# A four-layer sequence kernel: the last tile's downward products in reversed order with two score units between them, a finer wait for the values, and a bank of its own for the last expert

## The chip, the cores and the metric

The kernel runs on one core of one Trainium2 chip. The metric is device microseconds of one execution. Five engines work side by side and are tied by semaphores: TensorE (PE in the rows; its weight loads have a row of their own, PEld), VectorE (DVE), ScalarE (ACT), GpSimd (POOL) and SyncE (SP), which here issues DMAs.

## The reference

Four sequences (B = 4) of 512 tokens with 128 features pass four blocks, each closed by a residual sum and a layer norm. Cut to what matters:

```python
x = layernorm(x + attn0(x))   # 16 query heads of 8, 4 key/value heads, causal softmax, layer norm and Wo inside
x = layernorm(x + experts(x)) # gate over 4 usable experts, the best two mixed with weights cw
x = layernorm(x + attn1(x))   # one head, queries and keys of 64, causal softmax
x = layernorm(x + ffn1(x))    # 128 -> 512 -> 128 with a sine in between

def experts(x):
    h = silu(x @ w1[e]) * (x @ w3[e])     # 704 hidden features for each expert e
    y = h @ w2[e]                         # "down": 704 -> 128
    return sum_e cw[:, e] * y[e]
```

## The kernel before

The kernel works sequence by sequence; a sequence is called an element b, of four 128-token tiles t. Two elements overlap: while element b is in its first attention ("front"), element b - 1 is carried through the down products, the second norm, the second attention and the last block ("back"). The order on every engine is written out by hand; each engine runs its own list in order, and each wait is a semaphore count. No scheduler moves anything.

**The seam.** At the start of an element b ≥ 1, TensorE computes rough scores for the row maxima (`scores_for_max`) and, between them, the down products of element b - 1 (`experts_down`, L1231). The down work is cut into 32 pieces of three matmuls: piece n belongs to tile n // 8, expert n // 2 % 4, half n % 2. Pieces 0 to 20 lie between the scores; at piece 24 `transpose_max` puts the maxima into rows, ScalarE copies them out (`max_rows`, L761), and SyncE sends them by six small DMAs (L492) into `q_head` (three, semaphore `m_in[0]`) and `q_rest` (three, `m_in[1]`). Pieces 24 to 31 are tile 3, experts 0 to 3 in turn. Each fp32 matmul of a piece has two rows in the trace, so the 24 matmuls of pieces 24 to 31 are 48 rows there.

**The units.** After piece 31 come the 20 exact units (`exact_unit`, L1120): a unit fills two PSUM banks with scores, ScalarE takes their exponentials (`exps`, L763) into `probs`, and TensorE multiplies them by the values (`values`, L1151, in rows L1173). Unit n ≥ 2 waits for the exponentials of unit n - 2, whose banks it takes. `values` of step 0 stands behind unit 3, that of step 1 behind unit 5; `project1` of element b - 1 (L1250, its transposes L1255) behind unit 6. The tile `probs` is a part of `hidT`, the experts' hidden features that the down products read: slot 9 - n of it lies on hidden tiles 18 - 2n and 19 - 2n. So the first exponentials wait for all down products (`pe_down`, L766). Hidden tiles 0 to 4 and half of 20 belong to expert 0, 5 to 9 to expert 1, 10 to 14 to expert 2, 15 to 19 to expert 3.

**VectorE at the seam.** `mix` (L1780) adds the four experts of a tile, weighted, from the tile's PSUM bank (`DOWN_BANKS` = 5, 6, 7, 4). `norm_x2` (L1796) mixes tiles 0 to 2, then tile 3, and runs the layer norm's four stages: statistics, their sum, the variance, and, when GpSimd has given the root (L625), the scaling (L1619, `dve_x2`), for which `project1` waits. Then `uT_out(b, 0)` (L1687) copies the result of values step 0. The values of tile 0 go to bank 7 (where tile 2's down products lay) and those of tile 1 to bank 4 (tile 3's). The semaphore `dve_y2` is 2b - 1 when element b - 1 has three tiles mixed, 2b when it has four.

**The tail.** After the last element its back part runs alone, in two halves of two tiles. The 32 pieces (loop at L1547) have transposes and projections of the first half between them (`TAIL_SOONER`: `scores1` of group 0 after piece 29). VectorE mixes tile after tile (`tail_mix`, L2045): in order `maximum1(LAST, 0)`, `tail_mix(3)`, the statistics of the second half, `attend1(LAST, 0)` (L1841, reads the product of `values1`), `tail_x2(1)`. `keep_clock` (L1055) issues matmuls whose result nobody reads.

## Time and profile before

| | |
|---|---|
| median of 3 runs | 508.33 us (506.93 to 508.87) |
| profiled execution, its own time | 507.63 us |
| its span, first to last instruction | 505.9 us (1.7 us lie around it) |
| PE busy | 477.3 us (94%) |
| DVE / ACT / POOL busy | 351.7 / 244.0 / 86.5 us |
| mean granted TensorE clock | 0.989 |
| chain that ended last: PE / DVE / ACT | 70% / 16% / 6% of the span |

All terms below are worked out inside the profiled execution. It lies 0.7 us under the median of the runs, so a difference found in it is then taken off the median. In the timeline a row is: start in us, duration in us, engine, line, operation, output <- input, shape, count of instructions merged, and in brackets the idle time of the engine before it with what ended it. Of the seams there are three, at the starts of elements 1, 2 and 3 (about 136, 250 and 364 us); the tail begins at about 449 us.

### The profile page before, as it was taken

To read this page: it belongs to the slowest core of one execution; us is meant where nothing else is said; L and a number is where in the kernel's file an instruction comes from. 1 tells how busy PE (TensorE), PEld (TensorE's weight loads), DVE (VectorE), ACT (ScalarE), POOL (GpSimd) and SP (SyncE) were. 2 spreads that over 40 slices of the span, in tenths; PEclk is the share of its full clock that TensorE was granted. 3 is DMA by queue.
4 is the path that set the end of the run, shared out by engine and by line. 5 is a ranking of instruction groups with operands and counts; after the bars stand their busy time and mean duration, and the time that the engine had idled before them with its cause. 6 is when DMAs were issued, how large, how long until landed. Compare 5 with 4: busy or idle time off the path is not lost.

```text
span 505.9 us, 8256 instructions
## 1 busy us (share of the span) xinstructions
PE 477.3 (94%) x3151; PEld 349.9 (69%) x3151; DVE 351.7 (70%) x883; ACT 244.0 (48%) x403; POOL 86.5 (17%) x135
## 2 busy tenths in 40 slices
PE   9879979999999999999999999999999799999985
PEld 6533338888844478889844478889844387899865
DVE  6558546469945688589945688589945668554677
ACT  5475855430068658430068658430068638530364
POOL 6385410000013130000013130000013110000111
PEclk9979999999999999999999999999999989999999
DMA  2910504300000014010000015000000000000000
GB/s 66 273 71 2 158 13 97 68 2 1 2 3 1 0 41 117 1 43 1 2 4 1 0 41 117 1 21 1 3 4 0 1 0 3 0 22 1 2 0 22
DMA packets 15899, 15.27 MB, mean 30 GB/s; under 512 B 4446, under 2 KB 14500, under 8 KB 15572
## 3 DMA queue, kind: packets, MB, share of 16 engines
q1 hardware_dynamic: 15316, 11.87, 9.5%
q0 software_dynamic: 544, 2.88, 1.6%
q8 instruction: 25, 0.41, 0.3%
q14 instruction: 14, 0.11, 0.1%
HBM read 11.73 MB, written 2.82 MB: 29 GB/s over the span
## 4 chain that ended last, share of the span: by engine, by line
PE 70%; DVE 16%; ACT 6%; issue 3%; POOL 2%; DMA 1%; SPq 0%; POOLq 0%; DVEq 0%; ACTq 0%
PE ps L1244 13%; PE ps L1030 8%; PE ps L1032 8%; PE ps L1031 8%; PE ps L1173 7%; DVE negmax L1668 6%; PE ps L1147 6%; PE ps L1076 5%; ACT hidT L773 3%; PE ps L1072 2%; PE ps L1336 2%; PE ps L1146 1%; POOL ln_s L625 1%; PE ps L1310 1%; DMA q_head<-mparts 1%
## 5 line engine op out<-in xcount | busy, mean ns | idle before, releaser
L1668 DVE TENSOR_REDUCE negmax<-ps 128x2 f32<-128x768 f32 (+3 forms) x88 | 96.6, 1125 | 18.1 <-PE ps L1076 16.8
L773 ACT ACTIVATE hidT<-ps 128x1024 f32<-128x1024 f32 x80 | 78.8, 1028 | 44.3 <-PE ps L1147 44.1
L1244 PE MATMUL ps<-down,hidT 128*128 128x128 f32 x768 | 97.7, 275 | 0.0
L1244 PEld LDWEIGHTS ps<-down,hidT 128*128 128x128 f32 x768 | 94.7, 191 | 1.5
L1776 DVE TENSOR_TENSOR hidT<-silu,ps 128x512 f32<-128x512 f32 x88 | 59.4, 685 | 38.6 <-PE ps L1032 31.8
L804 ACT ACTIVATE silu<-ps 128x512 f32<-128x512 f32 x88 | 52.3, 598 | 54.1 <-PE ps L1032 53.9
L625 POOL TENSOR_TENSOR ln_s<-ln_s,power 128x1 f32<-128x1 f32 (+2 forms) x33 | 23.8, 722 | 313.4 <-DVE ln_s L1615 244.2
L1030 PE MATMUL ps<-x_hi,up_hi 128*128 128x512 f32 x176 | 70.8, 402 | 1.9 <-DVE x_lo L1730 1.1
L1032 PE MATMUL ps<-x_hi,up_lo 128*128 128x512 f32 x176 | 68.8, 391 | 0.0
L1031 PE MATMUL ps<-x_lo,up_hi 128*128 128x512 f32 x176 | 68.7, 390 | 0.0
L1076 PE MATMUL ps<-kstack,q_rest 96*128 96x256 bf16 (+2 forms) x192 | 51.8, 337 | 0.0
L1072 PE MATMUL ps<-future_h,ident_h 128*128 128x128 bf16 (+2 forms) x176 | 43.9, 249 | 2.9 <-DVE negmax L1668 1.6
L1147 PE MATMUL ps<-q_rest,kstack 128*128 128x512 bf16 x144 | 42.9, 381 | 2.5 <-ACT hidT L773 2.2
L761 ACT ACTIVATE mparts<-ps 48x512 bf16<-48x512 f32 x3 | 1.8, 592 | 83.6 <-PE ps L1116 83.6
L1173 PE MATMUL ps<-hidT,vext 128*32 128x512 f32 x320 | 41.4, 603 | 0.6 <-ACT hidT L773 0.6
L1030 PEld LDWEIGHTS ps<-x_hi,up_hi 128*128 128x128 f32 x176 | 33.1, 188 | 9.7 <-DVE lg L1741 1.3
L1032 PEld LDWEIGHTS ps<-x_hi,up_lo 128*128 128x128 f32 x176 | 33.0, 188 | 7.2
L1031 PEld LDWEIGHTS ps<-x_lo,up_hi 128*128 128x128 f32 x176 | 33.1, 188 | 6.1
L1147 PEld LDWEIGHTS ps<-q_rest,kstack 128*128 128x128 bf16 x144 | 11.8, 98 | 22.1 <-ACT hidT L773 13.0
L1076 PEld LDWEIGHTS ps<-kstack,q_rest 96*128 96x128 bf16 x192 | 19.3, 100 | 9.0 <-issue 1.5
L1072 PEld LDWEIGHTS ps<-future_h,ident_h 128*128 128x128 bf16 x176 | 17.5, 101 | 8.8 <-DVE negmax L1668 6.3
L1687 DVE COPY uT<-ps 128x512 f32<-128x512 f32 x16 | 11.1, 692 | 12.9 <-PE ps L1173 12.5
(263 smaller groups left out, 714.7 us busy)
## 6 DMA issues: line engine op xcount, KB each, us to landing
q_rest<-q_scr SPq DMA_DIRECT2D x12, 288.0 KB
hidT<-in_L_ffn_w POOLq DMA_DIRECT2D x2, 1408.0 KB, 10.1
down<-in_L_ffn_w SPq DMA_DIRECT2D x4, 320.0 KB, 3.8
q_scr<-qparts SPq DMA_DIRECT2D x12, 96.0 KB, 2.2
xin<-in_L_attn_x SPq DMA_DIRECT2D x4, 256.0 KB, 3.1
q_head<-q_scr SPq DMA_DIRECT2D x9, 96.0 KB
kstack<-k_scr SPq DMA_DIRECT2D x27, 32.0 KB
out<-y SPq DMA_DIRECT2D x3, 256.0 KB, 2.3
```

Of the source, the lines that this page charges most:

```text
L773: sc.activation(probs[:, slot(n), :].rearrange("p (a n) -> p a n", a=2), ps[:, pair:pair + 2, :], ACT.Exp, scale=SCALE0).then_inc(act_exp, 1)
L804: sc.activation(silu[:, m % 3, :], ps[:, W1_BANKS[m], :], ACT.Silu).then_inc(act_silu, 1)
L1030: mm(dst, hi, vhi, start=True, stop=False)
L1031: mm(dst, hi, vlo, start=False, stop=False)
L1032: return mm(dst, lo, vhi, start=False, stop=True)
L1072: mm(bank[:, :, qt * P:n], ident_h[:], future_h[:, 0:hn, :], start=True, stop=False, skip_group_check=True)
L1076: last = mm(bank[:, k, :], q_tile(qt)[0:ROWS, h, :], kstack[0:ROWS, h % H, 0:n], start=False, stop=True, skip_group_check=True)
L1147: last = mm(bank, kstack[:, h, cols(kb)], q_tile(t)[:, h::H, :], start=not masked, stop=True, skip_group_check=True)
L1173: last = mm(ps[32 * h:32 * h + 32, PV_BANKS[t], :], vext[:, kb, h, :], probs[:, slot(2 * n + h // 2), h % 2 * S:(h % 2 + 1) * S], start=(k ...
L1244: last = mm(ps[:, DOWN_BANKS[t], cols(e)], hidT[:, EXPERT_TILES[e][j], cols(t)], down[:, e * (FULL + 1) + j, :], start=(e == 0 and j == 0) ...
L1668: ve.tensor_reduce(negmax[:, qt, h0:h0 + 2 * hn].rearrange("p (a h) -> p a h", a=2), ps[:, pair:pair + 2, 0:hn * n].rearrange("p a (h n) - ...
L1776: ve.tensor_tensor(hidT[:, m, :], silu[:, m % 3, :], ps[:, W3_BANKS[m], :], ALU.mult).then_inc(dve_hid, 1)
```

## The change

- In `experts_down`, tile 3 runs its experts in the order 3, 2, 1, 0 (pieces 24 to 31); the first one begins the bank.
- Unit 0 is issued after piece 29 and unit 1 after piece 30; both were behind piece 31.
- The first exponentials of an element wait for a new semaphore `pe_down_free` (piece 27: experts 3 and 2 of tile 3 are through, so hidden tiles 10 to 19 and 21 are free, which carry the slots of units 0 to 4); those of unit 5 wait for all down products.
- `values` of tile 0 wait for three tiles mixed (`dve_y2` 2b - 1), those of tile 1 for four.
- On VectorE, `uT_out(b, 0)` for elements b ≥ 1 moves ahead of the scaling of the second norm.
- In the tail, the last piece pair of tile 3 (expert 0) writes bank 1 instead of bank 4; `tail_mix(3)` begins when experts 3, 2 and 1 are there (`pe_down_most`, after piece 29) and waits for `pe_down` only before expert 0. Four `keep_clock` calls write bank 3 instead of bank 1.

```diff
+TAIL_MIX_BANK = 1
+UNITS_FROM, UNITS_BESIDE, SLOTS_FREE = 28, (29, 30), 5
...
                 if n == 0 and not first(b):
+                    act.wait_ge(pe_down_free, b)
+                if n == SLOTS_FREE and not first(b):
                     act.wait_ge(pe_down, NT * b)
...
                         else:
-                            pe.wait_ge(dve_y2, 2 * b)
+                            pe.wait_ge(dve_y2, 2 * b - 1)
                     elif t == 1 and first(b):
                         pe.wait_ge(act_mrow, 3)
+                    elif t == 1:
+                        pe.wait_ge(dve_y2, 2 * b)
...
+                elif t == NT - 1:
+
+                    e = E - 1 - e
+                first_e, last_e = (E - 1, 0) if t == NT - 1 else (0, E - 1)
...
+                bank, where = DOWN_BANKS[t], e
+                begins = e == first_e and half == 0
+                if final(b) and t == NT - 1 and e == last_e:
+
+                    bank, where, begins = TAIL_MIX_BANK, 0, half == 0
                 for j in ((0, 1, 2), (3, 4, 5))[half]:
 
-                    last = mm(ps[:, DOWN_BANKS[t], cols(e)], hidT[:, EXPERT_TILES[e][j], cols(t)],
-                              down[:, e * (FULL + 1) + j, :], start=(e == 0 and j == 0),
+                    last = mm(ps[:, bank, cols(where)], hidT[:, EXPERT_TILES[e][j], cols(t)],
+                              down[:, e * (FULL + 1) + j, :], start=(begins and j == 0),
                               stop=(j == FULL), skip_group_check=True)
-                if e == E - 1 and half:
+                if e == last_e and half:
                     last.then_inc(pe_down, 1)
+                elif n == UNITS_FROM - 1:
+                    last.then_inc(pe_down_free, 1)
+                elif final(b) and n == DOWN_PIECES - 3:
+                    last.then_inc(pe_down_most, 1)
...
                         experts_down(prev, n)
+                        if n in UNITS_BESIDE:
+                            exact_unit(b, UNITS_BESIDE.index(n))
 
                 for n in range(0 if first(b) else NQ):
-                    exact_unit(b, n)
+                    if n >= len(UNITS_BESIDE):
+                        exact_unit(b, n)
...
-            keep_clock(3, 1)
+            keep_clock(3, 3)
...
-                layer_norm(b, back, 1, res, x2, var_x2, root_x2, dve_x2, tiles=(NT - 1,))
+                layer_norm(b, back, 1, res, x2, var_x2, root_x2, dve_x2, range(LN_STAGES - 1), (NT - 1,))
+                uT_out(b + 1, 0)
+                layer_norm(b, back, 1, res, x2, var_x2, root_x2, dve_x2, (LN_STAGES - 1,))
...
-                uT_out(b, 0)
                 if first(b):
+                    uT_out(b, 0)
...
-                dve.wait_ge(pe_down, NT * LAST + t + 1)
+                if t < NT - 1:
+                    dve.wait_ge(pe_down, NT * LAST + t + 1)
+                else:
+                    dve.wait_ge(pe_down_most, 1)
...
-                for e in range(E):
-                    ins = ve.scalar_tensor_tensor(res[:, t, :], ps[:, DOWN_BANKS[t], e * D:(e + 1) * D],
-                                                  cw[:, t, e:e + 1], (res if e else x1)[:, t, :], ALU.mult, ALU.add)
+                for k, e in enumerate(range(E - 1, -1, -1) if t == NT - 1 else range(E)):
+                    made = ps[:, DOWN_BANKS[t], e * D:(e + 1) * D]
+                    if t == NT - 1 and k == E - 1:
+                        dve.wait_ge(pe_down, NT * LAST + NT)
+                        made = ps[:, TAIL_MIX_BANK, 0:D]
+                    ins = ve.scalar_tensor_tensor(res[:, t, :], made, cw[:, t, e:e + 1], (res if k else x1)[:, t, :],
+                                                  ALU.mult, ALU.add)
                     tail.link(ins)
```

TensorE at a seam, before, from the transposes of the maxima (L1116) over pieces 24 to 31 (L1244) to values step 0 (L1173); L1146 and L1147 are a unit's mask and its scores:

```order
L1116 MATMUL ps<-ident_h,nparts 48x128 x3
L1244 MATMUL ps<-down,hidT 128x128 x24
L1146 MATMUL ps<-past_h,ident_h 128x512 [waits m_in0]
L1147 MATMUL ps<-q_head,kstack 128x512
L1146 MATMUL ps<-past_h,ident_h 128x512
L1147 MATMUL ps<-q_head,kstack 128x512
L1146 MATMUL ps<-past_h,ident_h 128x512
L1147 MATMUL ps<-q_head,kstack 128x512
L1146 MATMUL ps<-past_h,ident_h 128x512
L1147 MATMUL ps<-q_head,kstack 128x512
L1146 MATMUL ps<-past_h,ident_h 128x512 [waits m_in1,act_exp]
```

The same place after (the lines have moved: L1122, L1261, L1152, L1153):

```order
L1122 MATMUL ps<-ident_h,nparts 48x128 x3
L1261 MATMUL ps<-down,hidT 128x128 x18
L1152 MATMUL ps<-past_h,ident_h 128x512 [waits m_in0]
L1153 MATMUL ps<-q_head,kstack 128x512
L1152 MATMUL ps<-past_h,ident_h 128x512
L1153 MATMUL ps<-q_head,kstack 128x512
L1261 MATMUL ps<-down,hidT 128x128 x3
L1152 MATMUL ps<-past_h,ident_h 128x512
L1153 MATMUL ps<-q_head,kstack 128x512
L1152 MATMUL ps<-past_h,ident_h 128x512
L1153 MATMUL ps<-q_head,kstack 128x512
L1261 MATMUL ps<-down,hidT 128x128 x3
```

Six of the 24 matmuls stand behind unit 0 and unit 1, three and three; no matmul is added or removed, and units 2 and on keep their place.

VectorE at a seam, before, from tile 3's mix (L1790) to the first division (L1693):

```order
L1790 SCALAR_TENSOR_TENSOR res<-ps,cw,x 128x128 [waits pe_down]
L1790 SCALAR_TENSOR_TENSOR res<-ps,cw,res 128x128 [waits ch1] x3
L1605 BN_STATS stats<-res 128x6 [waits dve_y2]
L1609 MEMSET ln_s 128x1 [waits ch1]
L1611 BN_AGGR mv<-stats 128x2 x4
L1615 TENSOR_SCALAR ln_s<-mv 128x4 [waits ch1]
L1619 TENSOR_SCALAR x<-res,mv,ln_s 128x128 [waits root_x2]
L1619 TENSOR_SCALAR x<-res,mv,ln_s 128x128 x3
L1687 COPY uT<-ps 128x512 [waits pe_av]
L1693 RECIPROCAL rden<-ps 128x16 [waits pe_o]
```

After:

```order
L1814 SCALAR_TENSOR_TENSOR res<-ps,cw,x 128x128 [waits pe_down]
L1814 SCALAR_TENSOR_TENSOR res<-ps,cw,res 128x128 [waits ch1] x3
L1629 BN_STATS stats<-res 128x6 [waits dve_y2]
L1633 MEMSET ln_s 128x1 [waits ch1]
L1635 BN_AGGR mv<-stats 128x2 x4
L1639 TENSOR_SCALAR ln_s<-mv 128x4 [waits ch1]
L1711 COPY uT<-ps 128x512 [waits pe_av]
L1643 TENSOR_SCALAR x<-res,mv,ln_s 128x128 [waits root_x2]
L1643 TENSOR_SCALAR x<-res,mv,ln_s 128x128 x3
L1717 RECIPROCAL rden<-ps 128x16 [waits pe_o]
```

The copy of values step 0 stands between the variance and the scaling.

## Rows read from the trace of the kernel before

**Rows 1.** The page's chain that ended last, shares of the span by engine

```profile
PE 70%; DVE 16%; ACT 6%; issue 3%; POOL 2%; DMA 1%; SPq 0%; POOLq 0%; DVEq 0%; ACTq 0%
```

**Rows 2.** Timeline of the second seam: TensorE and ScalarE

```profile
249.62 5.62 PE L1244 MATMUL ps<-down,hidT 128*128 128x128 f32 x48
255.08 0.38 PE L1146 MATMUL ps<-past_h,ident_h 128*128 128x512 bf16 x1
...
256.14 1.94 ACT L773 ACTIVATE hidT<-ps 128x1024 f32<-128x1024 f32 x2 [5.83 <-PE ps L1147]
...
256.59 0.38 PE L1147 MATMUL ps<-q_head,kstack 128*128 128x512 bf16 x1
...
257.22 0.39 PE L1146 MATMUL ps<-past_h,ident_h 128*128 128x512 bf16 x1 [0.25 <-ACT hidT L773]
...
257.88 0.38 PE L1147 MATMUL ps<-q_rest,kstack 128*128 128x512 bf16 x1
...
258.13 0.39 PE L1146 MATMUL ps<-past_h,ident_h 128*128 128x512 bf16 x1
...
259.10 1.07 PE L1173 MATMUL ps<-hidT,vext 128*32 128x512 f32 x8
...
260.74 1.94 ACT L773 ACTIVATE hidT<-ps 128x1024 f32<-128x1024 f32 x2 [0.51 <-PE ps L1147]
...
262.77 0.57 PEld L1255 LDWEIGHTS ps<-ident,x 128*128 128x128 f32 x4
```

**Rows 3.** Timeline of the second seam: VectorE and GpSimd

```profile
255.28 0.35 DVE L1790 SCALAR_TENSOR_TENSOR res<-ps,cw,x 128x128 f32<-128x128 f32 x1 [1.85 <-PE ps L1244]
...
257.57 0.17 DVE L1615 TENSOR_SCALAR ln_s<-mv 128x4 f32<-128x4 f32 x1
...
257.82 1.01 POOL L625 TENSOR_TENSOR ln_s<-ln_s,power 128x4 f32<-128x4 f32 x1 [38.83 <-DVE ln_s L1615]
...
258.86 1.12 DVE L1619 TENSOR_SCALAR x<-res,mv,ln_s 128x128 f32<-128x128 f32 x4 [1.12 <-POOL ln_s L625]
...
260.24 0.69 DVE L1687 COPY uT<-ps 128x512 f32<-128x512 f32 x1 [0.26 <-PE ps L1173]
```

**Rows 4.** Last q_head issue of seams 1, 2, 3; tile view: time to landing

```profile
138.25 0.58 SPq L492 DMA_DIRECT2D q_head<-mparts  x1
...
251.57 0.59 SPq L492 DMA_DIRECT2D q_head<-mparts  x1
...
365.50 0.59 SPq L492 DMA_DIRECT2D q_head<-mparts  x1
...
DMA to landing us min/median/max: 1.7/1.7/5.3
```

**Rows 5.** DMA view of the second seam; timeline of its last q_rest issue

```profile
q_rest<-mparts SPq DMA_DIRECT2D x3, 12.0 KB, 2.0
...
253.47 0.59 SPq L492 DMA_DIRECT2D q_rest<-mparts  x1
```

**Rows 6.** Timeline of the first and the third seam: TensorE where unit 0 begins

```profile
141.16 0.38 PE L1146 MATMUL ps<-past_h,ident_h 128*128 128x512 bf16 x1
...
369.01 0.38 PE L1146 MATMUL ps<-past_h,ident_h 128*128 128x512 bf16 x1
```

**Rows 7.** Timeline of the tail: VectorE around the last mix

```profile
472.29 0.17 DVE L1830 TENSOR_SCALAR nmax<-nmax 128x2 f32<-128x2 f32 x1
...
473.03 0.35 DVE L2050 SCALAR_TENSOR_TENSOR res<-ps,cw,x 128x128 f32<-128x128 f32 x1 [0.57 <-PE ps L1244]
...
475.65 0.61 DVE L1847 SCALAR_TENSOR_TENSOR res<-ps,den,x 128x128 f32<-128x128 f32 x2
476.37 0.60 DVE L1639 TENSOR_SCALAR x<-res,mv,ln_s 128x128 f32<-128x128 f32 x2
```

**Rows 8.** Last element: a wait in the timeline, then the windows' granted clock (third-last number)

```profile
404.11 0.33 PE L1187 MATMUL ps<-ident,attn 128*128 128x128 f32 x1 [2.01 <-DVE attn L1639]
...
405.70:409.00 3.30, 3.30 (x17) 3.30 (x17) 1.96 (x9) 0.49 (x1) 0.55 (x1) 0.50 0.00 0
```

More of the change, by code:

```diff
@@ L367, in build @@
         pe_down = sem("pe_down")
+        pe_down_most = sem("pe_down_most")
+        pe_down_free = sem("pe_down_free")
         pe_x2 = sem("pe_x2")
@@ L1558, in _ @@
             transpose_p1(LAST, 0)
-            keep_clock(3, 1)
+            keep_clock(3, 3)
             values1(LAST, 0)
-            keep_clock(6, 1)
+            keep_clock(6, 3)
             tail_x2T(1)
-            keep_clock(2, 1)
+            keep_clock(2, 3)
             tail_qk(1)
@@ L1566, in _ @@
             tail_x3T(0)
-            keep_clock(2, 1)
+            keep_clock(2, 3)
             scores1(LAST, 1)
```

## The prediction

> **What bounds the kernel now.** I read the chain that ended last first: seven tenths of the span run through TensorE [rows 1], so an edit is worth what it takes out of TensorE's own time line, not what it takes out of another engine's waits. Then the timeline of a seam, engine by engine. At the second seam TensorE runs pieces 24 to 31 from 249.62 and begins unit 0 at 255.08: 5.46 us for eight pieces, 0.68 us each [rows 2]. Meanwhile ScalarE sits idle for 5.83 us, and its first exponentials start at 256.14, 1.06 us after unit 0 began [rows 2]. This is the most visible wait of the seam, but it is ScalarE's, not TensorE's. What TensorE loses is small: unit 1's last matmul starts at 256.59 and unit 2's first at 257.22; unit 2's last at 257.88 and unit 3's first at 258.13; unit 3's first at 258.13 and the values at 259.10 [rows 2]. From unit 0's start to unit 1's last matmul seven steps take 1.51 us, 0.216 us a matmul, so a unit of four is 0.865 us. Four units are 3.46 us of the 4.02 us from 255.08 to 259.10. Idle are 0.56 us: 0.63 - 0.22 = 0.41 before unit 2, 0.03 before unit 3, and 0.10 before the values, of which the last belongs to the start of the values and stays. So about 0.46 us can be had at a seam, wherever the units are put. After 259.10 TensorE paces ScalarE, which waits for it again (0.51 us before the exponentials of unit 4) [rows 2]. The tail is read from VectorE's rows, below.
>
> **The change, part by part.**
>
> *Units 0 and 1 between the last pieces.* Call T the start of unit 0 in the new order. It waits for its place behind piece 29, six pieces of 0.6825 = 4.10 us after the pieces begin: 249.62 + 4.10 = 253.72. It also waits for the three `q_head` DMAs. The third is issued at 251.57 and lands 1.7 us after its issue (smallest and median of the landings), at 253.27 [rows 4]. So at the second seam there is no new wait, with 0.45 us to spare. The third seam: unit 0 began at 369.01, the pieces hence at 363.55, place at 367.65; the third issue at 365.50 lands at 367.20 [rows 4, 6]: no wait. The first seam: unit 0 began at 141.16, pieces at 135.70, place at 139.79, but the third issue is late there, at 138.25, and lands at 139.95 [rows 4, 6]: a wait of 0.16 us, with pieces 30 and 31 and all later units queued behind it.
>
> From T, by the same durations: unit 0 to T + 0.865, piece 30 to 1.55, unit 1 to 2.41, piece 31 to 3.09. The exponentials of unit 0 start at T + 1.06; unit 2 began 257.22 - 256.14 = 1.08 us after them, so it may start at T + 2.14, and TensorE comes to it only at 3.09. Unit 1's exponentials start at T + 1.55 + 1.06 = 2.61; unit 3 may start some 1.02 us later, at 3.63, and TensorE comes at 3.96. Neither wait is left. Values step 0 starts at T + 3.96 + 0.865 + 0.10 = T + 4.92, where it was at T0 + 4.02. With T = T0 - 1.36 that is 0.46 us earlier at seams two and three, and 0.46 - 0.16 = 0.30 us at the first: **1.22 us** in all. Bounds of this term: 0.56 us at a seam if even the 0.10 us went, 1.7 in all; and nothing if switching between the two kinds of matmul cost what the waits give back. I take the sum, because the rows nearest to it, those of the seam itself, have the pieces and the units without a gap where one follows the other at 255.08.
>
> *The second DMA group.* Unit 2 waits for `q_rest`. Its last issue at 253.47 lands after 2.0 us, at 255.47 [rows 5]; unit 2 now wants it at 253.72 + 3.09 = 256.81. Slack 1.3 us, cost nothing; without that cover each tenth would be one on TensorE.
>
> *The reversed experts and the finer wait on ScalarE.* Same pieces, same durations. `pe_down_free` comes with piece 27, two pieces before unit 0, so it ends last for no exponential. Unit 5's wait for all pieces falls at T + 3.09, before unit 5 is computed at all. Cost nothing.
>
> *The values' wait.* Three tiles are mixed long before; step 1 needs tile 3's mix, which now begins after piece 31. VectorE started it 0.20 us after the pieces' end (255.28 against 255.08) [rows 3]; so now at T + 3.29, and it is done well before the 2.46 us worked out below for all up to the variance, so before T + 5.75. Step 1 stands behind unit 5, whose exponentials follow those of unit 4 at 260.74, 1.64 us after the values began [rows 2], so not before T + 6.5. Cost nothing; it is 0.8 us or more from costing.
>
> *The second norm, now later.* This is what is late next. From the start of tile 3's mix to the end of the variance VectorE took 257.74 - 255.28 = 2.46 us, and GpSimd's root began 2.54 after that start and took 1.01 [rows 3]. New: variance done at T + 5.75, root from 5.83 to 6.84. In between VectorE does the moved copy: it started 1.14 us after the values (260.24 against 259.10) and takes 0.69 [rows 2, 3], so T + 6.06 to 6.75, inside the root's time: the move hides it. The scaling follows the root by 0.03 and takes 1.12 [rows 3]: done at T + 7.99, at the second seam 261.7, against 259.98 before. `project1` loads its first operand at 262.77 [rows 2], 0.46 us earlier now: 262.3. Slack 0.6 us of what was 2.8. Cost nothing, but if the copy or the root ran 0.6 us later, TensorE would wait.
>
> *The tail.* `tail_mix(3)` waits 0.57 us for the last piece, between the end of `maximum1` at 472.46 and 473.03 [rows 7]. With three experts signalled after piece 29 the first mix starts at 472.50, and expert 0, three mixes later, finds its bank full. So the mix and the statistics end 0.53 us earlier. But `attend1` on VectorE stands between them and the second half's scaling, and it reads a product that nothing here makes earlier: its read starts at 475.65 and ends at 476.26, the scaling starts at 476.37 [rows 7]. The scaling can move to just behind it: 476.28. Gain **0.09 us**; bounds 0 and 0.53 (if `attend1`'s start at 475.65 was VectorE's own and not the product's). The nearest row is the one that reads the product. Four `keep_clock` calls in another bank and a shorter wait chain add nothing.
>
> Sum: 1.22 + 0.09 = 1.31 us, 507.63 - 1.31 = 506.3 for the profiled execution; off the median, 508.33 - 1.3 = **507.0 us**. A half per cent, 2.5 us, is about what a measurement of this kernel can tell from no change; this lies within it.
>
> **The rivals.**
>
> *Exponentials carry it.* Whoever reads the 5.83 us wait as the bound would have the exponentials' start, 1.36 us earlier at two seams and 1.21 at the first, carried through: 3.9 us, 504.4. Against it: TensorE has the same pieces and units to do before the values, and ScalarE waits for TensorE again right after [rows 2]. It would need idle time of TensorE that isn't there. Chance 0.05.
>
> *The slow stretch in the last element goes away.* In the profiled execution TensorE waits 2.01 us at 404.11 and soon after runs from 405.7 to 409.0 at a granted clock of 0.50, which is 1.2 GHz of 2.4 [rows 8]. In 3.3 us it did what 1.65 us do at full clock. Everything before that place moves by 1.2 us in the changed kernel, and if the fall hangs on more than the wait itself, it may not come. Then 507.0 - 1.65 = 505.4. Chance 0.13. The Trainium skill (TensorE: Matmul & The Clock Gate, "Why this matters for your kernels") warns only of idle gaps between bursts of matmuls that are longer than this one; by it the fall should not be there at all, and the time would be that of this rival. The rows disagree: the gap is 2.01 us and the clock fell after it.
>
> *The gain is given back.* `project1` waits for the scaling: with the root or the copy 1 us later than worked out, 0.4 us are lost of each 0.46, and the time is 508.2. The 0.6 us of slack speak against it, that the whole chain hangs on values step 0 by the moved copy speaks for it. A landing of `q_head` later than 1.7 us would do the same. Chance 0.12.
>
> *Slower.* The place is the same: the moved copy stands ahead of the scaling on VectorE and waits for the values, which wait for two units' exponentials. From a delay of 0.6 + 0.46 = 1.06 us in that chain a seam is slower than before; at 2 us late each of three seams loses 0.9 us, and the time is 508.33 + 2.8 = 511.1. For it speaks only that the trace of before has no such order; against it that each term is a row. Chance 0.05.
>
> **How the numbers follow.** The forecast, 507.0, has 0.65, with bounds of 506.5 (all idle time gone, the tail's half) and 507.6 (half of it). The range has to reach the 505.4 of the clock's rival on one side and the 508.2 of the gain given back on the other: 505.3 to 508.4, which leaves out the carried exponentials, the slower case and some noise. The runs before spread by 1.9 us themselves. Faster by over 0.5% means under 505.8: the carried exponentials and most of the clock's rival, 0.15. Slower by over 0.5% means over 510.9: 0.03. Within: 0.82.
>
> **What would show it.** At each seam unit 0 starts 1.2 to 1.4 us earlier against the pieces, with pieces 30 and 31 seen between the units, and no idle row ahead of units 2 and 3; a DMA wait before unit 0 only at the first seam. Values step 0 comes some 9.0 us after piece 24 begins, where it was 9.48. The scaling ends later than before against the pieces, and `project1` shows no wait on it. In the tail the last mix has no idle time, `attend1` still starts after the product, and the scaling follows it without a gap. The prediction is wrong if `project1` waits for VectorE, if unit 0 waits for the DMA at every seam, or if the units' matmuls start apart where a piece stands between them.

## The result, and the profile after

| | kernel before | changed kernel |
|---|---|---|
| median of 20 runs each | 508.54 us (506.28 to 511.35) | 505.66 us (502.85 to 509.71) |
| ratio, 95% interval | | 0.9946 (0.9929 to 0.9963), by which it is 2.75 us less (1.9 to 3.6) |
| profiled execution, its own time | 507.63 us | 505.83 us |
| its span | 505.9 us | 504.1 us |
| mean granted TensorE clock in it | 0.989 | 0.992 |

The time went the way of the forecast and lies in its range, but the difference is twice the 1.3 us that the sum gave. It is a gain of 0.54% (0.37 to 0.71); to one of over half a per cent the prediction had given 0.15. The chain that ended last is, by engines, as it was [rows 1]:

```profile
PE 69%; DVE 16%; ACT 7%; issue 3%; DMA 2%; POOL 2%; SPq 1%; POOLq 0%; DVEq 0%; ACTq 0%
```

The timeline of the second seam, TensorE and ScalarE, answers to [rows 2]:

```profile
249.04 4.29 PE L1261 MATMUL ps<-down,hidT 128*128 128x128 f32 x36
...
253.16 0.38 PE L1152 MATMUL ps<-past_h,ident_h 128*128 128x512 bf16 x1
...
254.03 0.83 PE L1261 MATMUL ps<-down,hidT 128*128 128x128 f32 x6
254.23 1.02 ACT L779 ACTIVATE hidT<-ps 128x1024 f32<-128x1024 f32 x1 [4.49 <-PE ps L1153]
...
254.69 0.38 PE L1152 MATMUL ps<-past_h,ident_h 128*128 128x512 bf16 x1
...
255.56 0.83 PE L1261 MATMUL ps<-down,hidT 128*128 128x128 f32 x6
255.76 1.02 ACT L779 ACTIVATE hidT<-ps 128x1024 f32<-128x1024 f32 x1 [0.51 <-PE ps L1153]
...
256.23 0.38 PE L1152 MATMUL ps<-past_h,ident_h 128*128 128x512 bf16 x1
...
257.09 0.38 PE L1152 MATMUL ps<-past_h,ident_h 128*128 128x512 bf16 x1
...
258.05 1.06 PE L1181 MATMUL ps<-hidT,vext 128*32 128x512 f32 x8
...
261.72 0.58 PEld L1276 LDWEIGHTS ps<-ident,x 128*128 128x128 f32 x4
```

Unit 0 begins 4.12 us after piece 24 (it was 5.46), piece 30 follows 0.87 us later, unit 1 1.53, piece 31 2.40, unit 2 3.07 and unit 3 3.93 us after it, and none of them has idle time in front: the 0.25 us before unit 2 [rows 2] is gone. Values step 0 starts 9.01 us after piece 24, where it was 9.48. VectorE and GpSimd there, which answer to [rows 3]:

```profile
256.43 0.35 DVE L1814 SCALAR_TENSOR_TENSOR res<-ps,cw,x 128x128 f32<-128x128 f32 x1 [3.57 <-PE ps L1261]
...
258.96 1.01 POOL L629 TENSOR_TENSOR ln_s<-ln_s,power 128x4 f32<-128x4 f32 x1 [40.55 <-DVE ln_s L1639]
...
259.18 0.69 DVE L1711 COPY uT<-ps 128x512 f32<-128x512 f32 x1 [0.29 <-PE ps L1181]
...
260.01 1.12 DVE L1643 TENSOR_SCALAR x<-res,mv,ln_s 128x128 f32<-128x128 f32 x4
```

The copy lies inside the root's time, the scaling ends at 261.13, and `project1` loads its first operand (L1276) at 261.72 with no wait on it: 0.6 us of slack are left.

The first seam is different. These are SyncE's issues, three in one row, and TensorE where unit 0 begins; they answer to [rows 4] and [rows 6]:

```profile
135.75 2.81 SPq L496 DMA_DIRECT2D q_head<-mparts  x3
...
139.72 0.39 PE L1152 MATMUL ps<-past_h,ident_h 128*128 128x512 bf16 x1 [0.41 <-DMA q_head<-mparts]
```

The three issues take 2.81 us there; they take 1.82 at the other two seams. Unit 0 waits 0.41 us for the last to land. The DMA view of these 2.81 us has, beside the packets of `q_head`, one packet of 16 KB on the queue that the page calls instruction:

```profile
q8 instruction: 1, 0.02, 2.4%
```

The same view of the other two seams has none. Over the three seams of all 14 profiles the group of three takes 2.17 to 2.81 us each time that such a packet falls into it (14 times) and 1.82 to 1.85 us each time that none does (28 times). So the long issue comes together with a transfer of program code. The code looks to be TensorE's: between two such packets of the changed kernel TensorE has 231 to 299 instructions (matmuls and weight loads), no other engine more than 81. Why an issue of SyncE is longer then, no run shows.

One yardstick serves all kernels below: from the start of the maxima's transposes (L1122, just ahead of piece 24) to the start of values step 0. The kernel before has 9.82, 9.82 and 9.83 us at the three seams; the changed one 9.92, 9.34 and 9.34.

The tail, TensorE's product and VectorE around the last mix, answers to [rows 7]:

```profile
470.71 0.17 DVE L1856 TENSOR_SCALAR nmax<-nmax 128x2 f32<-128x2 f32 x1
470.78 0.34 DVE L2083 SCALAR_TENSOR_TENSOR res<-ps,cw,x 128x128 f32<-128x128 f32 x1
...
474.05 0.61 DVE L1873 SCALAR_TENSOR_TENSOR res<-ps,den,x 128x128 f32<-128x128 f32 x2 [0.68 <-PE ps L1331]
474.57 0.59 DVE L1663 TENSOR_SCALAR x<-res,mv,ln_s 128x128 f32<-128x128 f32 x2
...
473.01 0.94 PE L1331 MATMUL ps<-four 128*128 128x128 f32 x6
```

The mix follows `maximum1` without a gap, `attend1` waits 0.68 us for the product, and the scaling starts 0.52 us after `attend1`, where it was 0.72. From the last seam's values to the end of the span it is 132.61 us, 0.25 less than before (132.86).

So the rows show -0.10 + 0.48 + 0.49 + 0.25 = 1.12 us in this profile. The profiled time fell by 1.80 us, of which the rest lies in element 0, in code that the change doesn't touch (135.37 us to the first seam's transposes before, 134.69 after). By the ratio the runs fell by 2.75 us. That gap is what the experiments are about.

### The profile page after: what moved, and what is told of

It is laid out like the page before. It is cut to its first block, busy times and chain, and to the rows that moved or that the text cites. A ratio compares the mean times of both kernels' runs of the same rounds, so it can differ in the third digit from the quotient of the medians.

```text
span 504.1 us, 8263 instructions
## 1 busy us (share of the span) xinstructions
PE 474.7 (94%) x3151; PEld 349.6 (69%) x3151; DVE 351.4 (70%) x883; ACT 244.3 (48%) x403; POOL 86.5 (17%) x135
## 4 chain that ended last, share of the span: by engine, by line
PE 69%; DVE 16%; ACT 7%; issue 3%; DMA 2%; POOL 2%; SPq 1%; POOLq 0%; DVEq 0%; ACTq 0%
PE ps L1261 12%; PE ps L1036 8%; PE ps L1037 8%; PE ps L1038 8%; PE ps L1181 7%; DVE negmax L1692 6%; PE ps L1153 6%; PE ps L1082 4%; ACT hidT L779 3%; PE ps L1357 2%; PE ps L1078 2%; PE ps L1152 1%; DMA q_head<-mparts 1%; PE ps L1331 1%; POOL ln_s L629 1%
## 5 line engine op out<-in xcount | busy, mean ns | idle before, releaser
L1261 PE MATMUL ps<-down,hidT 128*128 128x128 f32 x768 | 98.7, 275 | 0.0
L1261 PEld LDWEIGHTS ps<-down,hidT 128*128 128x128 f32 x768 | 95.6, 191 | 2.4
L1082 PE MATMUL ps<-kstack,q_rest 96*128 96x256 bf16 (+2 forms) x192 | 50.4, 330 | 0.0
L1153 PE MATMUL ps<-q_rest,kstack 128*128 128x512 bf16 x144 | 42.9, 381 | 2.5 <-ACT hidT L779 2.2
L1153 PEld LDWEIGHTS ps<-q_rest,kstack 128*128 128x128 bf16 x144 | 11.7, 98 | 22.4 <-ACT hidT L779 13.0
```

The lines of the kernel that those rows point to most:

```text
L1082: last = mm(bank[:, k, :], q_tile(qt)[0:ROWS, h, :], kstack[0:ROWS, h % H, 0:n], start=False, stop=True, skip_group_check=True)
L1153: last = mm(bank, kstack[:, h, cols(kb)], q_tile(t)[:, h::H, :], start=not masked, stop=True, skip_group_check=True)
L1261: last = mm(ps[:, bank, cols(where)], hidT[:, EXPERT_TILES[e][j], cols(t)], down[:, e * (FULL + 1) + j, :], start=(begins and j == 0), sto ...
```

## The experiments

In every run's record stands the mean granted clock. Its values gather some 0.0034 apart (the most frequent are 0.995, 0.992, 0.989, 0.985 and 0.982). That is what one stretch of 3.4 us at a granted clock of 0.50 makes of a span of 505 us (half of 3.4 by 505), and the traces show such stretches, single or two or three in a row. So the number of stretches in a run can be estimated as the distance of its mean clock from 1 by 0.0034, to the nearest whole number. Held against the stretches in the 14 traces the estimate is right in 12 and one too high in e7 and e9. One reason is that every trace also ends at a granted clock of 0.50, from 0.6 to 3.2 us before the end of the span. This is that window of the kernel before, with the granted clock third from the end; no engine computes in it:

```profile
504.60:505.90 1.30, 0.00 (x0) 0.00 (x0) 0.00 (x0) 0.00 (x0) 0.00 (x0) 0.50 0.34 96
```

TensorE's last matmul ends 5.2 to 5.3 us before the end of the span in all 14, so this last stretch takes something off the mean clock and costs no time.

What a stretch costs depends on where it lies. At half clock TensorE loses at most half of 3.4 us, 1.7, and in the last element it is 1.60 to 1.65 us (below). In element 0, where TensorE also waits for data, it can be less: e5's profile has 10.2 us at half clock there and comes to the first seam only 0.72 us after that of e11, which is the same kernel and has 3.4 us. From run to run of one kernel 0.0034 of mean clock goes with 1.1 us on the mean (0.6 to 1.5 over the 17 rows of the table). The table has all kernels; "without the clock" is the mean time less the full 1.7 us for each 0.0034 (1 minus the mean clock, by 507 us), so it takes off as much as the clock can have cost; the last column is the yardstick at the three seams in the profile. The kernels were timed in five groups, the changed kernel's first runs and four of experiments; the rows "before, beside" are the kernel before in the experiments' groups.

| kernel | median us | ratio to the kernel before, 95% | mean clock | stretches a run | without the clock | seams us |
|---|---|---|---|---|---|---|
| changed kernel | 505.66 | 0.9946 (0.9929 to 0.9963) | 0.9904 | 2.7 | 501.0 | 9.92, 9.34, 9.34 |
| e1 | 508.42 | 0.9987 (0.9962 to 1.0012) | 0.9881 | 3.4 | 502.3 | 9.82, 9.82, 9.82 |
| e2 | 506.46 | 0.9946 (0.9920 to 0.9972) | 0.9890 | 3.3 | 501.2 | 9.56, 9.34, 9.34 |
| e3 | 508.47 | 0.9992 (0.9969 to 1.0016) | 0.9881 | 3.3 | 502.7 | 9.82, 9.82, 9.82 |
| e4 | 506.06 | 0.9941 (0.9918 to 0.9965) | 0.9899 | 2.8 | 501.1 | 9.80, 9.34, 9.34 |
| before, beside e1 to e4 | 508.81 | | 0.9869 | 3.9 | 502.3 | |
| e5 | 505.39 | 0.9957 (0.9936 to 0.9978) | 0.9905 | 2.5 | 500.6 | 9.34, 9.34, 9.34 |
| e6 | 508.06 | 1.0001 (0.9981 to 1.0022) | 0.9878 | 3.4 | 501.9 | 9.82, 9.82, 9.82 |
| e7 | 505.11 | 0.9938 (0.9913 to 0.9964) | 0.9950 | 1.6 | 502.5 | 9.33, 9.70, 9.34 |
| e8 | 506.65 | 0.9984 (0.9958 to 1.0010) | 0.9940 | 1.8 | 504.0 | 9.82, 9.82, 9.82 |
| before, beside e5 to e8 | 507.96 | | 0.9882 | 3.4 | 502.0 | |
| e9 | 507.64 | 0.9979 (0.9956 to 1.0002) | 0.9894 | 3.2 | 502.1 | 9.82, 9.82, 9.82 |
| e10 | 505.99 | 0.9945 (0.9921 to 0.9968) | 0.9888 | 3.3 | 500.3 | 9.34, 9.34, 9.34 |
| e11 | 505.33 | 0.9935 (0.9910 to 0.9960) | 0.9907 | 2.6 | 500.6 | 9.34, 9.34, 9.34 |
| before, beside e9 to e11 | 507.93 | | 0.9873 | 3.7 | 502.1 | |
| e12 | 508.21 | 1.0000 (0.9976 to 1.0024) | 0.9862 | 4.0 | 501.6 | 9.81, 9.34, 9.34 |
| before, beside e12 | 508.17 | | 0.9880 | 3.4 | 502.5 | |

**The kernels by themselves, and each half alone.** e1 is the kernel before, e4 the changed kernel once more. e2 has the seam alone; against the changed kernel:

```diff
-                if final(b) and t == NT - 1 and e == last_e:
-                    bank, where, begins = TAIL_MIX_BANK, 0, half == 0
...
-                if t < NT - 1:
-                    dve.wait_ge(pe_down, NT * LAST + t + 1)
-                else:
-                    dve.wait_ge(pe_down_most, 1)
+                dve.wait_ge(pe_down, NT * LAST + t + 1)
```

e3 has the tail alone:

```diff
-                        if n in UNITS_BESIDE:
-                            exact_unit(b, UNITS_BESIDE.index(n))
...
-                elif t == NT - 1:
+                elif t == NT - 1 and final(b):
...
-                layer_norm(b, back, 1, res, x2, var_x2, root_x2, dve_x2, range(LN_STAGES - 1), (NT - 1,))
+                layer_norm(b, back, 1, res, x2, var_x2, root_x2, dve_x2, tiles=(NT - 1,))
```

> The kernel before, unchanged, timed against itself: it tells what a difference of zero looks like. By either theory a ratio of 1.000 within 0.003. Its executions also give the spread of the granted clock: in the profiled one half-clock stretches of 6.8 us in the first element and 3.4 us in the last cost some 5 us of half rate; if these lengths vary from run to run, times from 506 to 511 us go with mean clocks from 0.995 down to 0.985.

> The seam part alone (reversed experts, units 0 and 1 between the pieces, finer waits, moved copy); the tail as before. Theory 1, that the gain is what the rows of the two traces show at the seams: +0.1, -0.47 and -0.48 us, so -0.8 us, ratio 0.998. Theory 2, that the seams bring what the rows of one execution do not show (fewer stretches at half clock, since the waits ahead of units 2 and 3 are gone): -2 to -2.6 us, ratio 0.995 to 0.996.

> The tail part alone (last expert in its own bank, the mix of tile 3 started sooner, four fillers in another bank); the seams as before. Theory 1: -0.1 to -0.25 us, ratio 0.9995. Theory 2 (the missing 1.4 us come from here): -1.5 us or more, ratio 0.997.

> The changed kernel timed again beside the others on one chip. Theory 1 (the trace's sum, -1.1 us without the first element's luck): ratio 0.997 to 0.998. Theory 2 (the measured -2.75 us is the change's own): ratio 0.9946 again. The sum of the seam part alone and the tail part alone should be this one's difference.

The difference of the whole is repeated (0.9941 beside 0.9946). The seam alone has all of it, 0.9946; the tail alone nothing that these runs can tell from no change, though its 0.25 us are in the row of the profile: 132.60 us from the last seam's values to the end. So the time is that of theory 2: the seam brings more than its rows show. Less the clock's share at its full price, though, the seam alone lies 1.1 us under the kernel before and the changed kernel 1.2 to 1.3, which is what the rows show. At 1.1 us for each 0.0034 it would be 1.5 and 1.8 to 1.9 us, a few tenths more than the rows have.

**The place of the units.** e5 puts both units behind piece 30, e6 both behind piece 31, all else as changed:

```diff
-UNITS_FROM, UNITS_BESIDE, SLOTS_FREE = 28, (29, 30), 5
+UNITS_FROM, UNITS_BESIDE, SLOTS_FREE = 28, (30, 30), 5
...
-                        if n in UNITS_BESIDE:
-                            exact_unit(b, UNITS_BESIDE.index(n))
+                        for unit, piece in enumerate(UNITS_BESIDE):
+                            if piece == n:
+                                exact_unit(b, unit)
```

> The changed kernel with one number different: units 0 and 1 stand together behind piece 30, so that only piece 31 lies between unit 1 and unit 2. Unit 0 then has its place 0.68 us later against the pieces. Theory 1 (the rows of TensorE's own time line are the whole gain): the wait for the query rows at the first seam, 0.41 us in the changed kernel, goes; unit 2 comes 2.41 us and unit 3 3.28 us behind unit 0's start, later than the 2.14 and 3.1 us at which their banks are free, so no wait comes in its place. From the maxima's transposes to values step 0: 9.34 us at all three seams, where the changed kernel has 9.92 (or 9.80), 9.34 and 9.34. Time some 0.5 us below the changed kernel, about 2.0 us below the kernel before if the rest of the 2.75 us stays. Theory 2 (the 1.4 us that the rows don't show come with units that stand singly between pieces): those are lost, 1.3 to 1.8 us below the kernel before, ratio about 0.997.

> The changed kernel with units 0 and 1 behind piece 31, the place that they have in the kernel before; the reversed experts, the values' finer wait, the earlier copy and the tail stay as changed. It isolates the place. Theory 1: the waits of 0.41 and 0.03 us before units 2 and 3 are back, so 9.82 us from the maxima's transposes to values step 0 at each seam as in the kernel before, and only the tail's 0.24 us are left: ratio 0.9995, within the noise of no change. Theory 2 (the gain hangs on the finer waits or on the earlier copy, not on the place): 1.4 to 2 us stay, ratio 0.996 to 0.997, though the stretch is back at 9.82 us.

e6 takes the time of the kernel before, with an interval of 0.2% to either side. The reversed experts, the finer waits and the earlier copy bring nothing by themselves that these runs can tell; the gain goes with the place of the units. The timeline of e6 at its second seam shows the waits back, 0.25 us before unit 2, as in [rows 2]:

```profile
257.09 0.39 PE L1152 MATMUL ps<-past_h,ident_h 128*128 128x512 bf16 x1 [0.25 <-ACT hidT L779]
...
258.97 1.07 PE L1181 MATMUL ps<-hidT,vext 128*32 128x512 f32 x8
```

e5, and e11, which is the same kernel, have 9.34 us at all three seams. In e11 the three issues of the first seam were long again, 2.58 us, but unit 0 begins without idle time (SyncE, then TensorE, of e11):

```profile
135.21 2.58 SPq L496 DMA_DIRECT2D q_head<-mparts  x3
...
134.49 4.96 PE L1261 MATMUL ps<-down,hidT 128*128 128x128 f32 x42
139.28 0.38 PE L1152 MATMUL ps<-past_h,ident_h 128*128 128x512 bf16 x1
```

Since unit 0 and 1 stand 0.68 us later there, the long issue is covered, and one piece behind them is enough for unit 2 to find its banks free. Medians of 505.39 and 505.33 us beside 505.66 and 506.06 agree with the 0.5 us expected, and are too close to be told apart from the changed kernel by these runs, which come from other groups: by the ratios to the kernel before beside them e5 gained 2.2 us and e11 3.3, the changed kernel 2.75 and e4 3.0.

**Waits filled with idle matmuls.** e7 (the changed kernel) and e8 (the kernel before) have idle matmuls in two waits of element 0 and in the last element's 2.01 us wait [rows 8]; e9 and e10 in the last element's alone, eight instead of twelve:

```diff
                     project_qk(b + 1, 0)
+                else:
+                    keep_clock(8, 0)
                 transpose_z(b, 2)
```

> The changed kernel with idle matmuls put into three of TensorE's waits that it doesn't touch: 12 and 24 small ones in element 0, before the scores that wait for the late query rows and before its unit 0, and 12 of the 128 x 128 kind (0.156 us each, 1.87 us together) in the 2.01 us wait of the last element after which the granted clock is 0.50 for some 3.4 us. Theory 1 (the clock falls after an idle wait): the stretch at 0.50 in the last element is gone, worth half of 3.4, 1.7 us; with one of those in element 0 gone as well, 3.4 us. 1.7 to 3.4 us below the changed kernel, 502.3 to 504 beside 505.7. Theory 2 (the fall has another cause than the wait): the stretch stays in the profile, and the time is that of the changed kernel or up to 0.5 us more where the idle matmuls outlast their wait.

> The kernel before with the same idle matmuls in the same three waits. It tells where the part of the measured 2.75 us comes from that the rows don't show (they show 1.1 to 1.3). Theory A (the rest is the clock: the kernel before falls to 0.50 in more of its runs than the changed one): with the falls taken away from both, the changed kernel with filled waits lies only 1.1 to 1.4 us below this one. Theory B (the rest is time that every run of the changed kernel saves where the profiles don't show it): it still lies 2.5 us or more below this one.

> The kernel before with 8 idle 128 x 128 matmuls (1.8 us, a little less than the wait) in the last element's 2.01 us wait alone. Read so far: the runs' mean granted clock is 0.987 to 0.988 in the kernel before and in all kernels with units 0 and 1 behind piece 31, 0.989 to 0.9905 in those with the units between the pieces; one stretch of 3.4 us at 0.50 takes 0.0034 of the mean clock and 1.7 us of time. Theory L (the rest of the measured gain comes from the last element: the kernel before falls there in nearly every run, the changed one in fewer): this kernel gains the full price of a stretch, 1.6 to 1.7 us, and its mean clock is 0.0033 higher, about 0.991; the changed kernel with the same filling gains clearly less. Theory E (the stretches that differ lie elsewhere, in element 0): both gain alike, 1.2 to 1.7 us, and the changed kernel stays 2.5 us below this one.

> The changed kernel with the same 8 idle matmuls in the same wait. Theory L: some 1.2 to 1.4 us below the kernel before with the filled wait, which is the part that the rows show, and less than 1 us below the changed kernel as it is (mean clock 0.992). Theory E: 2.5 us or more below the kernel before with the filled wait, 1.2 to 1.7 us below the changed kernel as it is (mean clock 0.9935).

In all four profiles the stretch of the last element is gone. TensorE and the windows (granted clock third from the end), e10:

```profile
403.14 1.95 PE L1065 MATMUL ps<-ident 128*128 128x128 f32 x16
405.31 0.33 PE L1195 MATMUL ps<-ident,attn 128*128 128x128 f32 x1 [0.23 <-DVE attn L1665]
...
405.20:408.60 3.40, 2.74 (x22) 2.55 (x23) 2.92 (x12) 0.95 (x2) 0.54 (x1) 1.00 0.00 0
```

The two kernels with filled waits lie 1.54 us (e7 under e8) and 1.65 us (e10 under e9) apart by their medians, 2.1 and 1.6 us by their means, where the kernels themselves lie 2.75 us apart by the ratio. That leans to theory A and theory L, the 1.2 to 1.4 us of the rows, but nine and twelve runs don't settle it: the 95% intervals of the means, 0.7 to 3.4 and 0.6 to 2.6 us, hold theory B's and theory E's 2.5 as well. With that wait filled the two have about as many stretches, 1.6 and 1.8, 3.3 and 3.2. Theory L's other numbers were met in part at most. e9 gained 0.3 us by its median and 1.1 by its ratio (-0.1 to 2.2), where 1.6 to 1.7 was expected, and its mean clock rose by 0.0021 and not by 0.0033; e10 gained nothing and has more stretches than the changed kernel, 3.3 instead of 2.7. Both, like e7 and e8, have in their profiles a stretch at about 75 us, behind a wait of 0.98 us that all kernels have there; of the profiles without filling only e3's shows one. TensorE and the windows of e10 there:

```profile
75.33 0.33 PE L1208 MATMUL ps<-ident,x 128*128 128x128 f32 x1 [0.98 <-DVE x L1665]
...
76.80:80.20 3.40, 3.40 (x10) 2.68 (x9) 1.99 (x4) 1.74 (x3) 0.87 (x1) 0.52 0.15 40
```

Why a filling at 403 us should go with a stretch at 77 us no run here shows. For e7 theory 1 held in the profile and not in the time, 505.11 us where 502.3 to 504 was expected. A part of that is the filling's own price. The twelve idle matmuls are 24 passes, 0.112 us apart, 2.7 us and not the 1.87 counted, and the matmul behind them comes 0.49 us later than without them, in e8 too. Without the clock's share e7 and e8 are 0.7 to 1.5 and 1.1 to 2.0 us longer than the kernels that they are made from (at 1.1 and at 1.7 us a stretch); the rest may be the filling of element 0, which was not tried alone.

**The version with both units behind piece 30, again.** The label of e11 speaks of a filling that the kernel doesn't have.

> Units 0 and 1 together behind piece 30, without idle matmuls, once more beside the others: the version with 9.34 us at all three seams. From the rows 0.5 us below the changed kernel, so 1.6 below the kernel before at equal clock, 2.0 to 2.8 us with the higher mean clock of kernels whose units stand between the pieces (about 0.990); ratio 0.9945 to 0.996. If the higher clock is chance, its mean clock is that of the kernel before (0.987 to 0.988) and the ratio 0.997.

Its mean clock of 0.9907 and e5's 0.9905 are those of kernels with units between pieces; the ratio is a little under what was expected.

**The last element set back.** All 149 runs of unfilled kernels with units 0 and 1 behind piece 31 (17 of them beside e12) have 3.6 stretches on the mean, 13 of them two or fewer. The 68 runs with units between the pieces have 2.7, and 34 of them two or fewer. In the profiles, too, the last element's wait doesn't always bring a stretch: of the ten in which it is not filled, e12's among them, eight have one. e12 asks whether the difference hangs on what the seams are like or on when the last element comes:

```diff
                     experts_up(b, m, more, back)
+                    if b == B - 2 and m == 7:
+                        keep_clock(6, 0)
```

> The changed kernel with 6 idle 128 x 128 matmuls (12 passes of 0.112 us, 1.34 us) among the matmuls of the experts in the last element but one, where TensorE has no wait: from there on everything comes some 1.3 us later, as late as in the kernel before, and the last element's own work is that of the changed kernel. Rows: 9.34 us at the second and third seam as in the changed kernel, and 1.3 us longer from the second seam's values to the third seam. Counted so far: a run has 3.6 stretches of 3.4 us at half clock on the mean with units 0 and 1 behind piece 31 (132 runs, 8% with two or fewer), 2.7 with the units between pieces (68 runs, 50% with two or fewer). Theory P (it matters at which time the last element comes, as the rival of the slow stretch had it): the count goes back to 3.6, mean granted clock 0.9876, time 1.3 + 1.4 = 2.7 us above the changed kernel, that of the kernel before. Theory S (it matters what the seams are like): the count stays at 2.7, mean clock 0.990, time 1.3 us above the changed kernel, 507.0, ratio about 0.997.

The time and the count are near those of theory P: 508.21 us, 2.5 above the changed kernel (2.8 by the means), with 4.0 stretches a run and not one of the twelve runs under three. The second and the third seam are those of the changed kernel. From the second seam's values to the third seam's transposes it is 105.47 us where all others have 104.1, so the idle matmuls set all that follows back by 1.37 us, and no more; the rest goes with the lower clock. But theory P's reason, the time at which the last element comes, isn't shown by it. The count rose by 1.3 (95%: 0.7 to 2.0), and in no profile has the last element's wait more than one stretch behind it. Element 0 is over before the idle matmuls come, and there e12's profile has 10.2 us at half clock and the changed kernel's 3.4, so a part of the higher count may lie where the set-back can't reach. And e12 was timed beside the kernel before (3.4 stretches) and not beside the changed kernel. Three kernels at the last element's wait: first the changed one, then e11, then e12, each with TensorE's row behind the wait and the window of the 3.4 us that the question is about.

```profile
402.55 0.33 PE L1195 MATMUL ps<-ident,attn 128*128 128x128 f32 x1 [2.01 <-DVE attn L1663]
...
403.60:407.00 3.40, 3.40 (x17) 3.40 (x18) 2.41 (x10) 0.49 (x1) 0.54 (x1) 0.50 0.00 0
```

```profile
401.43 0.33 PE L1195 MATMUL ps<-ident,attn 128*128 128x128 f32 x1 [2.01 <-DVE attn L1664]
...
402.40:405.80 3.40, 3.40 (x31) 3.40 (x32) 2.43 (x10) 0.49 (x1) 0.54 (x1) 1.00 0.00 0
```

```profile
405.78 0.33 PE L1195 MATMUL ps<-ident,attn 128*128 128x128 f32 x1 [2.02 <-DVE attn L1665]
...
407.20:410.60 3.40, 3.40 (x19) 3.40 (x18) 2.14 (x9) 0.49 (x1) 0.55 (x1) 0.51 0.00 0
```

The same wait of 2.01 us is followed by half clock in the first and the third and by full clock in the second, where TensorE does 31 instead of 17 matmuls in the same time. From the last seam's values to the end e11 takes 131.01 us and e5, which has no stretch there either, 130.96; the changed kernel 132.61. That is the price of one stretch at this place, 1.60 to 1.65 us, read from the span.

What is settled: the gain goes with the place of the units (e5 has it, e6 has not), and 1.1 to 1.3 us of the changed kernel's are seen in its time line (in its own profile, e2's and e4's). Beside that the kernels with the units between the pieces have fewer stretches at half clock, 0.8 a run by the estimate; this is worth 0.8 us (0.0025 of mean clock at 1.1 us for each 0.0034) to 1.4 us (0.82 by 1.7). With the lower price some 0.5 us of the gain has no row. What stays open is why they have fewer, and which wait it is that falls less often. The last element's is the one that the profiles point to: all four profiles of unfilled kernels with the units behind piece 31 have its stretch, three of five of those with units between the pieces have it; ahead of the first seam the four have seven stretches and the five have nine, so no fewer. But the two without it are both the kernel with the units behind piece 30 (e5, e11); both profiles of the changed kernel have it. And e2, with 3.3 stretches, e10 and the 4.0 of e12 don't fit a story of that wait alone.

## Why the prediction was right in its sign and short in its size

**What bounds the kernel.** Right. TensorE's chain paces the seam; ScalarE's exponentials start 1.3 us earlier against the pieces and wait again right after (0.51 us before those of unit 1), so nothing of the 3.9 us of the rival of the exponentials came.

**Units between the pieces, 0.46 us a seam.** Right, row for row: 0.48 and 0.49 us at the second and third seam, no wait before units 2 and 3, unit 2 at T + 3.07 and unit 3 at T + 3.93 where T + 3.09 and T + 3.96 were worked out. The start of the values kept its 0.10 us.

**The first seam, 0.30 us.** The mechanism was right and its size was off. Unit 0 waits there for the last query rows, as worked out, but the issue is not of one length: the three issues took 2.81 us in the changed kernel's profile, 2.68 in e4, 2.70 in e12, 2.44 in e2 and 2.21 in e10, and the yardstick followed at 9.92, 9.80, 9.81, 9.56 and 9.34 us. Over some 2.2 us each tenth of issue time is a tenth of TensorE's. The prediction took the 2.41 us of one profile (0.16 us of wait), without asking what made it longer than the 1.82 us of the other seams; a packet on the instruction queue falls into it there as well. The gain at this seam is 0.48 us at best and -0.10 at worst.

**The second DMA group, the finer waits, the reversed experts, the norm.** Each was costed at nothing, and no wait is seen on any of them. The scaling ended at T + 7.97 (T + 7.99 worked out), and 0.6 us of slack to `project1` are left, as worked out. The rival of the gain given back doesn't show there; the part of it that spoke of `q_head` is the first seam.

**The tail, 0.09 us.** Measured 0.25 in the changed kernel (0.21 to 0.27 with e3, e4, e6 and e12 against the kernel before, e1 and e2). The product comes first for `attend1`, as worked out. The mis-sized term is the step from `attend1` to the scaling. It was taken as the end of the recorded span; but an instruction with nothing left to wait for starts 0.09 us before the recorded end of the one ahead of it (474.57 beside 474.05 + 0.61), so the scaling moved by 0.20 us against `attend1`, and not by 0.09; `attend1` itself came 0.04 us earlier.

**The sum.** 1.22 + 0.09 = 1.31 us worked out. In the changed kernel's own profile it is 1.12 us, since its first seam had the longest issue of all; in e4's 1.2. The rows bear the sum out, with its two misses, the first seam and the tail, of opposite sign. The runs allow it and don't prove it: without the clock's share the changed kernel and e4 lie 1.2 to 1.9 us under the kernel before, by the price of a stretch.

**The rival of the slow stretch, where the size fell short.** It was put down as all or nothing, with a chance of 0.13, and a gain of 1.65 us. The price was right for that place (1.60 to 1.65 us). The trace of the changed kernel still has the stretch, so by its profile the rival is false. In the runs it is half true: stretches come less often, 2.7 instead of 3.6 in a run, worth 0.8 to 1.4 us, though not shown to be those of the last element. One profile shows whether a stretch came in that execution, and not how often it comes. What there was of the kernel before was one profile, with a mean clock of 0.989, and three run times; the mean clocks of its runs, which say that, came with the experiments. The rival's reason, that everything before that place moves by 1.2 us, fits e12 and isn't shown by it. The sentence on the Trainium skill's warning (TensorE: Matmul & The Clock Gate, "Why this matters for your kernels") stands as the rows had it: the wait is 2.01 us, and the clock did fall after it, in eight of the ten profiles in which it is not filled.

**What was luck.** The bounds of the sum alone were 506.5 to 507.6, and 505.66 lies under them. That the stated range holds it is owed to this rival, for whose sake it was stretched to 505.3. With the measured difference in stretches added, the forecast would have been 508.3 - 1.3 less 0.8 to 1.4, 505.6 to 506.2 us.

## What to carry to other kernels

Cost a moved step by the idle time of the engine that paces the stretch, not by the longest wait that is seen next to it: 0.46 us a seam were there, 5.83 us of ScalarE's wait were not. Where a trace shows a stretch at half clock behind a wait, take the mean clock of many runs before giving it a chance, since one profile doesn't tell how often it comes: here kernels that differ by little more than a microsecond ahead of it had 2.7, 3.6 and 4.0 stretches a run, a difference as large as the edit's own. Let a unit that waits for a transfer stand one piece later than it could: the units behind piece 30 lose nothing at the seams where the data are early (9.34 us) and cover a long issue where they are late (2.58 us in e11).

## What the runs showed of the hardware that was not expected

- A DMA issue of SyncE that takes 0.55 to 0.60 us as a rule took up to 1.53 us in a group of three (the shortest, middle and longest of that group in the changed kernel: 584, 588 and 1535 ns), mostly at the first seam (three issues in 2.2 to 2.8 us there, 1.82 as a rule). In e7 and e8 the first seam was free of it (1.85 us), and the second had it (2.59 and 2.39). In each of these groups, and in no other at a seam, the DMA view has one packet of 16 KB on the instruction queue. In e7 and e8, which have more matmuls in element 0, that packet came at the second seam and the long issue with it.
- Stretches at half clock came in lengths of 3.4 us or two or three times that (element 0 of e12: 10.2 us), also behind a wait of 0.98 us (5 of 14 profiles), and the same wait can be followed by one or not (the last element's 2.01 us: 8 of 10).
- The price of a stretch at half clock hangs on its place: 1.60 to 1.65 us in the last element, 0.72 us for two more of them in element 0 (e5's profile beside e11's), nothing at the end of the span.
- A kernel that differs only by 1.37 us of idle matmuls in the last element but one had 4.0 such stretches in a run instead of 2.7.

```profile
312.29 1.50 PE L1065 MATMUL ps<-ident 128*128 128x128 f32 x12
```

This row is all that e12 has more than the changed kernel (TensorE in its last element but one); its median is 2.5 us higher.
